# Layer 0 products of the fourth group one chunk sooner, and the third piece of w1 requested and rounded later

### Which function is being tuned?

```python
e = stack([tbl_f[ids[:, f]] for f in range(39)], axis=1)      # (1024, 39, 16)
x0 = xk = e
for idx in range(3):                                          # 128 maps each
    out = einsum('bid,bjd,ijs->bsd', x0, xk, w[idx].reshape(39, fk, 128)) + b[idx][None, :, None]
    outs.append(out); xk = out
z = concatenate(outs[1:], axis=1).sum(axis=-1)                # (1024, 256)
h = concatenate([z, dense_ctx], axis=1)
h = maximum(h @ W_top1 + b_top1, 0.0); h = maximum(h @ W_top2 + b_top2, 0.0)
y = h @ W_top3
```

### What was edited?

The layer 0 matmuls of the fourth group (index 3) come three chunks behind their pair products, instead of four. The third piece of w1 (chunks 4 and 5) is requested behind the second wait, together with the last two. Its roundings move from ahead of tile 0 to behind chunks 2 and 3; those of chunks 6 to 9 move back by one or two chunks.

```diff
-FIRST_LAYER_SLOTS = (None, None, (0, 2, 3), (-8, 2, 4), (5, 3, 4), (0, 3, 6), (0, 3, 6))
+FIRST_LAYER_SLOTS = (None, None, (0, 2, 3), (-8, 2, 3), (5, 3, 4), (0, 3, 6), (0, 3, 6))
@@ sync
             sp.wait_ge(s_emb[0], 16 * GATHER_C[0])
-            for c in range(1, 3):
-                load_w1(sp, c)
+            load_w1(sp, 1)
             sp.wait_ge(s_emb[1], 16 * GATHER_C[1])
-            for c in range(3, CHUNKS // 2):
+            for c in range(2, CHUNKS // 2):
                 load_w1(sp, c)
@@ scalar
             w1_high(2)
             w1_high(3)
-            w1_high(4)
-            w1_high(5)
...
-                    if at in (2, 4):
-                        w1_high(4 + at)
-                        w1_high(5 + at)
+                    if at in (2, 4, 5):
+                        w1_high({2: 4, 4: 6, 5: 8}[at])
+                        w1_high({2: 5, 4: 7, 5: 9}[at])
@@ vector
             w1_low(2)
             w1_low(3)
-            w1_low(4)
-            w1_low(5)
             blocks_out(1)
...
-                    if 2 <= at <= 5:
-                        w1_low(4 + at)
+                    for r in {2: (4,), 3: (5,), 4: (6, 7), 5: (8,), 6: (9,)}.get(at, ()):
+                        w1_low(r)
```

### What did one profiled run look like?

The page is one execution under the profiler, slowest core; times in us unless marked ns, Lnnn a source line. Parts: engine busy times, 40 slices in busy tenths (PEclk is TensorE's granted clock), DMA queues, the critical chain, the costliest instruction groups (busy, mean ns, idle before and its releaser), DMA issues.

```text
span 190.4 us, 2931 instructions; the slowest of 8 cores (186.7 to 190.4 us)
## 1 busy us (share of the span) xinstructions
PE 172.7 (91%) x808; PEld 138.6 (73%) x808; DVE 142.6 (75%) x410; ACT 126.4 (66%) x428; POOL 127.9 (67%) x135
## 2 busy tenths in 40 slices
PE   0075999999999799999979999999999999989995
PEld 0075788887777587777757777887777887868994
DVE  1225797987999788998769986999986987894001
ACT  0133776889677599756868776979767999872012
POOL 1784664788889898868784889999585919680000
PEclk9999699999999999999999999999999999999999
DMA  5581614137101499821550001700000000000000
GB/s 95 152 289 42 207 19 116 26 53 225 40 7 28 105 256 341 295 91 28 103 203 5 2 3 29 279 24 0 0 0 0 5 0 0 2 0 3 0 0 0
DMA packets 7419, 14.63 MB, mean 77 GB/s; under 512 B 2722, under 2 KB 5194, under 8 KB 7276
## 3 DMA queue, kind: packets, MB, share of 16 engines
q1 hardware_dynamic: 5866, 13.98, 24.6%
q0 software_dynamic: 1408, 0.34, 1.9%
q10 hardware_dynamic: 130, 0.14, 0.3%
HBM read 13.93 MB, written 0.52 MB: 76 GB/s over the span
## 4 chain that ended last, share of the span: by engine, by line
PE 55%; POOL 23%; DMA 11%; issue 6%; DVE 3%; SPq 1%; POOLq 0%; ACT 0%; DVEq 0%; ACTq 0%
POOL act_part L377 13%; PE t_ps L595 11%; PE t_ps L596 10%; PE t_ps L597 10%; POOL emb L367 8%; PE x_ps L607 8%; PE sh_ps L680 5%; DMA x_shift<-x_dram 4%; DMA w_raw<-w0ab 4%; PE p_ps L632 2%; PE t_ps L666 2%; DMA x_dram<-emb 2%; DVE dve_part L836 2%; DMA emb<-table,idx 1%; POOL x_t L402 1%
## 5 line engine op out<-in xcount | busy, mean ns | idle before, releaser
L494 ACT ACTIVATE act_part<-t_ps,x_t 128x128 f32<-128x128 f32 x320 | 91.9, 377 | 30.6 <-PE t_ps L597 26.3
L836 DVE SCALAR_TENSOR_TENSOR dve_part<-t_ps,x_t,dve_part 128x128 f32<-128x128 f32 x272 | 76.6, 342 | 10.2 <-PE t_ps L597 9.6
L595 PE MATMUL t_ps<-w_hi,x_hi 128*128 128x512 f32 (+1 forms) x160 | 75.5, 472 | 4.4 <-DVE x_lo L792 3.2
L377 POOL TENSOR_TENSOR act_part<-act_part 128x256 f32<-128x256 f32 (+1 forms) x67 | 65.7, 980 | 18.7 <-DVE act_part L847 5.8
L596 PE MATMUL t_ps<-w_lo,x_hi 128*128 128x512 f32 (+1 forms) x160 | 63.0, 394 | 0.0
L597 PE MATMUL t_ps<-w_hi,x_lo 128*128 128x512 f32 (+1 forms) x160 | 62.9, 393 | 0.0
L367 POOL DMA_INDIRECT emb<-table,idx x44 | 47.9, 1089 | 20.6 <-issue 10.3
L595 PEld LDWEIGHTS t_ps<-w_hi,x_hi 128*128 128x128 f32 x160 | 30.4, 190 | 14.7 <-DVE x_lo L792 2.1
L596 PEld LDWEIGHTS t_ps<-w_lo,x_hi 128*128 128x128 f32 x160 | 30.6, 191 | 9.0
L597 PEld LDWEIGHTS t_ps<-w_hi,x_lo 128*128 128x128 f32 x160 | 30.5, 191 | 6.6
L607 PE MATMUL x_ps<-pair,w_sum 117*128 117x384 f32 (+2 forms) x98 | 30.9, 420 | 0.0
(11 more groups left out here) (68 smaller groups left out, 114.2 us busy)
## 6 DMA issues: line engine op xcount, KB each, us to landing
x_shift<-x_dram SPq DMA_DIRECT2D x4, 877.5 KB
w_sb<-L_rec_w SPq DMA_DIRECT2D x1, 2496.0 KB
p_sb<-L_rec_w SPq DMA_DIRECT2D x4, 512.0 KB
x_shift<-x_dram SPq DMA_DIRECT2D x4, 351.0 KB
wt_sb<-W_top SPq DMA_DIRECT2D x2, 512.0 KB
w_raw<-w0ab SPq DMA_DIRECT2D x1, 819.0 KB
emb<-table,idx POOLq DMA_INDIRECT x44
x_rep<-x_dram SPq DMA_DIRECT2D x4, 175.5 KB
```

The costliest lines, as they stand in the source:

```text
L377: pool.tensor_tensor(u[:, to:to + count, :], u[:, to:to + count, :], u[:, of:of + count, :], ALU.add).then_inc(s_sum, 1)
L494: ins = act.activation(act_part[:, tile % 2, PER * ACT_CHUNKS.index(c) + w, :], t_ps[:, (CHUNKS * tile + c) % BANKS, w * MAPS:(w + 1) * MAPS],
L595: pe.matmul(dst, hi, w1_hi[:, cols], start=True, stop=False)
L836: dve.scalar_tensor_tensor(out=acc, in0=src, scalar=x0, in1=other, op0=ALU.mult, op1=ALU.add).then_inc(s_acc, 1)
```

### What were the times without the change?

| | us |
|---|---|
| time, median of 3 runs | 191.87 (191.44 to 192.48) |
| the profiled execution | 192.64 |
| its span on the slowest core, core 3 | 190.4 |
| spans of the other cores | 186.7 to 188.8 |
| PE busy on core 3 | 172.7 (91%) |
| DVE, ACT, POOL busy on core 3 | 142.6, 126.4, 127.9 |

### Did it help?

Run time went up by 0.66%.

The kernel became slower: 192.88 us median against 191.77 us (22 runs each), ratio 1.0066 with a 95% interval of 1.0046 to 1.0086. The profiled execution took 192.48 us; its slowest core, core 5, spans 190.2 us.

The account below looks back on a forecast made before the run. TensorE on the slowest core was taken as busy nearly without a break, so only its pauses count. Products 0, w1's roundings -0.3 to +0.3 us: 191.7 us, between 190.4 and 192.9.

Parts of the forecast that it names:

- The products' part: Fourth group's layer 0 products: pause ahead of its chunks 1.18 to about 0.5 us, new 0.7 us wait; net 0.
- The lighter start: Before tile 0, core 0: two roundings off ScalarE and VectorE give back 0.3 us of a 0.85 us wait.
- the price of the later roundings: Core 3, behind chunk 5: one more 0.7 us rounding ahead of chunk 7's additions may cost up to 0.65 us.
- w1's part: Roundings taken from ahead of tile 0 and put behind later chunks: -0.3 to +0.3 us in sum.
- The forecast's way to a slower result: Late roundings push VectorE; fourth group's first pair product 0.7 us later, all behind follows: 192.6 us.

### Why was the prediction wrong?

The prediction was 191.7 us, within 190.4 and 192.9, with no change as the likeliest outcome; 192.88 us was measured, 0.66% slower. That is just inside the range, but it is a slowdown clear of noise, and the forecast had put only 0.20 on it. The forecast came in two parts.

**The products' part was right, one size aside.** I said that the largest TensorE pause, 1.18 us ahead of the fourth group's chunks, would shrink, and that the first product, which began 0.06 us after its pair product ended, would now make TensorE wait about 0.7 us, so that the two cancel. Run alone on the kernel before, this part measured a ratio of 1.0014 (0.9982 to 1.0045). The new wait is 0.70 to 0.86 us. The old pause fell to 0.23 us where I had said 0.5.

**The lighter start was right in kind.** Two roundings fewer on each of ScalarE and VectorE ahead of tile 0 were to give back 0.3 us of a wait of 0.85 us. Of that wait 0.57 us came back (0.85 to 0.28), but about 0.25 us went again at chunk 4, whose low part is now rounded behind chunk 2, so the net is near the 0.3. The second loss was not in the forecast.

**The step that failed is the price of the later roundings.** I priced them by the work that they add to VectorE, "may cost up to 0.65 us, partly hidden", and summed w1's part to between -0.3 and +0.3 us. Alone it measured a ratio of 1.0073, about 1.4 us of 191.8. What I left out is that these roundings are behind ScalarE's and VectorE's work on the chunk that TensorE has just finished. In that stretch, near 28 us, TensorE's results reach the other three engines late on some cores, by up to 2.7 us on the slowest (by the trace chunk 4 ended at 25.75, and ScalarE went on at 28.49). In the kernel before, the parts of chunks 6 and 7 were rounded by then, and TensorE ran on through it. In the changed kernel they came behind the late release, and TensorE stood at chunk 6 for 2.32 us.

**The main cause of the slower time** is thus the lost lead of the roundings of w1's chunks 6 to 9, together with a late release from TensorE that was there before: it stopped TensorE for 2.32 us at chunk 6 on the slowest core. With these roundings one to two chunks earlier and everything else of the change kept, late request included, the kernel took 190.92 us, a ratio of 0.9961 (0.9938 to 0.9985). With the third piece requested early but the roundings late, the ratio stayed at 1.0047 (1.0013 to 1.0081), so the request is not the main cause. A smaller effect of it may exist: on core 6 of the changed kernel ScalarE waited 1.42 us for the piece and TensorE 0.99 us at chunk 4, but core 6 was not the slowest. With the roundings early and the request late, one core showed the same (1.41 and 0.98 us), and the kernel was still faster than before.

**The forecast's way to a slower result came near the time, 192.6 us, by chance: its mechanism was another.** It had VectorE pushed back until the pair product came 0.7 us late. In fact TensorE waited 0.70 us for the pair product on the slowest core, as on the others, and the stop came 19 us earlier, at chunk 6.

**The signs of it were in the trace of before.** On core 3 the three engines all went on between 30.8 and 31.05, over 1.1 us after chunk 5's end at 29.63, and on core 1 VectorE and GpSimd at about 29, VectorE after 2.32 us of waiting. The prediction took no account of it, as it cost TensorE little while the low parts were ready (0.28 us on core 1). On cores 0 to 3 of the changed kernel the spans are 186.4 to 187.6 us, and none has that stop; in the profiled execution the slower time is made by the one core that does. That core had also begun tile 0 some 1.4 us later than core 0 (18.29 against 16.88), so a stop on an early core need not show in the time.

**What stays open.** With the roundings of 6 to 9 late but those of 4 and 5 as before, the ratio was only 1.0016 (0.9984 to 1.0048); in its profile the late release fell at chunk 6 instead of chunk 4. So the lost lead alone is not enough, and why the moment of the late release moves with the schedule, or why it exists at all, is not shown. Nor is the share of chunks 8 and 9 beside 6 and 7 settled, but chunk 8 has one: TensorE waited for its low part for 0.29 us on core 4 of the changed kernel, and for 0.19 and 0.57 us on two cores when w1's part ran alone. A wait of about 1 us for VectorE's sums near 96 to 99 us, on some cores of several kernels (1.12 us on core 3 of the kernel before), is not explained either.

### What carries over to other kernels?

Work that feeds TensorE but stands, in another engine's queue, behind the consumption of TensorE's own last result needs a lead in time, not only an order that fits: here 0.1 us of lead was enough on most cores, and on the slowest TensorE stood for 2.3 us. Price such a move by the largest lateness that any core shows in that stretch, since the metric is the slowest core. When a change takes work off a busy start, move only what has slack (chunks 4 and 5 here) and leave the rest of the queue where it stood.

### What did the runs show of the hardware?

- Near 26 to 31 us, on some cores, two or three of ScalarE, VectorE and GpSimd resume together 1 to 2.7 us after the end that the trace gives to the TensorE work that they wait for (core 5 of the changed kernel: 2.7 us on ScalarE, 2.0 us on VectorE). In the runs of before, the two cores that were slowest most often had medians 0.8 to 1.3 us above the others: cores 1 and 3 in one batch (188.9 against 187.6 to 187.9), cores 5 and 7 in the other (188.5 and 188.6 against 187.3 to 187.7).
- The first pair product of the fourth group took 2.13 us on core 5 beside a row of four GpSimd adds, and 0.56 us on core 0, where GpSimd's row of the same kind had begun 1.3 us ahead of it. Core 5, timeline:

```profile
47.43 2.13 DVE L783 TENSOR_TENSOR pair<-x_rep,x_shift 117x384 f32<-117x384 f32 x1
47.84 4.14 POOL L376 TENSOR_TENSOR act_part<-act_part 128x512 f32<-128x512 f32 x4
```

In the kernel before, the changed one and the one with the products alone, the product ended 1.71 to 1.74 us after GpSimd's row had begun, on every core but two, whether it began 0.45 us ahead of that row (and took 2.18 us) or 0.95 us behind it (and took 0.78 us). On the two others it began 1.3 to 1.4 us behind and took 0.56 us. So the row of GpSimd, and not the start of the product, set its end.

The Trainium skill, page "SBUF — State Buffer", section "SBUF: two separate sides", says that VectorE with two SBUF inputs and GpSimd reading SBUF take a shared pair of ports as an exclusive lock, which the one that starts first holds for a whole instruction. The trace fits a lock: the product seems to run its 0.56 us only once GpSimd's first add is done (estimate: 1.72 less 0.56 is 1.16 us, and one of the four adds in 4.14 us takes about 1.03). It does not fit the order of the recorded starts, as the product's row begins ahead of GpSimd's (47.43 against 47.84). Either way the end of this product, and so TensorE's wait for it, hangs on where GpSimd is.
